# Flamingo block on one core: the first layer's second softmax tile is multiplied by VectorE instead of GpSimd

## The chip, the cores and the metric

The kernel runs on one core of one Trainium2 chip. The metric is the device time of one execution in microseconds (us); lower is better. TensorE is called PE, VectorE DVE, ScalarE ACT, GpSimd POOL and the queue that issues most loads SP, as in the profile. PEld is PE's weight load.

## The reference

Two layers of gated cross-attention with a feed-forward net each, over 16 batch items of 256 tokens by 256 features (`x`), with 77 context rows per item. The first layer's attention is the part that the change touches:

```python
Q = (q @ W_q).reshape(b, sq, H, DK).transpose(0, 2, 1, 3)        # q = layernorm(x), H = 16 heads, DK = 16
scores = jnp.einsum('bhqd,bhkd->bhqk', Q, K) / jnp.sqrt(jnp.float32(DK))
scores = jnp.where(mask, scores, jnp.float32(-1000000000.0))
attn = jax.nn.softmax(scores, axis=-1)                            # over 77 keys
out = jnp.einsum('bhqk,bhkd->bhqd', attn, V)
x = x + jnp.tanh(g_xattn[0]) * (out @ W_o)
x = x + jnp.tanh(g_ffn[0])   * L0_ffn(layernorm(x))               # fp4-quantised gated FFN, 704 wide
x = x + jnp.tanh(g_xattn[1]) * L1_xattn(layernorm(x))             # 16 heads of 64, rotary, layer norms
x = x + jnp.tanh(g_ffn[1])   * L1_ffn(layernorm(x))               # butterfly FFN, 1024 wide
```

## The kernel before

The outer loop runs over the 16 batch items. One item's tokens make two tiles of 128 tokens (t = 0 and 1). The work on an item is cut into named steps: `a_...` are steps of the first layer, `b_...` of the second. Each engine has a list of its own, written out by hand (`ORDER_PE`, `ORDER_DVE`, `ORDER_ACT`, `ORDER_POOL`, `ORDER_SP`), of the steps that it does in one turn of the loop. A number behind a step says how many items back it works: in `a_d1:1` the step `a_d1` works on item i-1 while `a_m1:0` works on item i. So three items are in flight. Engines wait for one another by semaphores that count up. Items 0 and 1 begin among the preparation of weights (`BEGIN_...`), turns 0 to 2 are written out, turns 3 to 15 are a hardware loop (`Fori`), and three more turns empty the pipeline.

The first layer's softmax for one tile holds 16 heads by 77 keys, 1232 values on each of 128 partitions, in a part of the array `AR` called `pa`. Step by step:

- `a_s{t}` (PE): scores into `psA`. `a_s{t}` (DVE, L1521 and L1523): maximum and subtraction. `a_s{t}` (ACT, L775): exponential.
- `a_m{t}` (DVE, function `total`): sum over the keys (`sm`, L1532) and its reciprocal (`rl`, L1534), which counts up semaphore `a.rl`.
- `a_n{t}` (POOL, function `share`, L615): multiplies the tile by the reciprocal in place and counts up `a.pn`.
- `a_pt0` to `a_pt2` (PE) transpose tile 0 in groups of 4, 4 and 2 blocks of 128x128, `a_pt3` to `a_pt5` those of tile 1. The groups alternate between the two banks `A0` and `A1` of `psB`. ACT copies each group out (`a_pt{n}`, L650, semaphore `a.pt`). From the third group on, PE waits until the copy of the group two before is done, since it needs that bank again.
- `a_o` (PE): probabilities times values. Then `b_fT:2`, `a_y0`, `a_y1`.

One more wait matters. The bank `A1` also holds the result of the feed-forward net's second product (`a_d{t}`) of the item before. DVE's `a_d1:1` (L1538, `xb<-psB,tg,x`) reads it and adds it to the residual; it counts up `a.x2`. The second transposed group `a_pt1` is the first to write that bank again, so it waits for `a.x2`: `if n < 2 ...: pe.wait_ge((a.hqT, a.x2)[n], T * i)`.

The relevant parts of the lists before:

```python
ORDER_DVE = ( ... "a_s1:0 a_m0:0 b_y1:2 a_m1:0 a_d1:1 b_fst:2 b_st:1 b_fnm:2 b_nm:1 a_y0:0 a_y1:0 ..." )
ORDER_PE  = ( ... "b_y10:2 b_y11:2 a_d10:1 a_d11:1 a_pt0:0 a_pt1:0 a_pt2:0 a_pt3:0 a_pt4:0 a_pt5:0 a_o:0 b_fT:2 a_y0:0 ..." )
ORDER_SP  = "a_k:0 a_x:0 b_k:1 b_v:1 a_v:0 b_y:2 "
```

`b_fst:2` and `b_st:1` take the layer norm's statistics (L1502, L1506) and the variance plus epsilon (`ve_g` at L1678, `ve_b` at L1648); POOL makes the inverse root (L581); `b_fnm:2` and `b_nm:1` normalise (L1511). `a_T` transposes the next item's normalised tokens (`xn_a`), for which SP's `a_x` has loaded `xa`.

Of the kernel before, what the change touches and what calls it, by code (L numbers as in the profile page):

```python
# [11 lines left out]
ALU = mybir.AluOpType  # L12
# [4 lines left out]
K = 77  # L17
T, C = S // P, D // P
# [31 lines left out]
def bc(ap, dim, n):  # L50

    wide = ap.unsqueeze(dim)
    shape = list(wide.shape)
    shape[dim] = n
    return wide.broadcast_to(tuple(shape))


class Chain:


    def __init__(self, eng, sem, per):
        self.eng, self.sem, self.per, self.base, self.n = eng, sem, per, 0, 0
# [17 lines left out]
class SemaphoresA:  # L80


    def __init__(self, sem):
        self.ve = sem("a_ve")
        self.rstd = sem("a_rstd")
        self.xn = sem("a_xn")
        self.T_ps = sem("a_T_ps")
        self.xT = sem("a_xT")
        self.q_ps = sem("a_q_ps")
        self.qT = sem("a_qT")  # L90
        self.s_ps = sem("a_s_ps")
        self.sub = sem("a_sub")
        self.p = sem("a_p")
        self.rl = sem("a_rl")
        self.pn = sem("a_pn")
        self.pt_ps = sem("a_pt_ps")
        self.pt = sem("a_pt")
        self.ot_ps = sem("a_ot_ps")
        self.ot = sem("a_ot")
        self.y_ps = sem("a_y_ps")  # L100
        self.x1 = sem("a_x1")
        self.g_ps = sem("a_g_ps")
        self.gu_ps = sem("a_gu_ps")
        self.th = sem("a_th")
        self.h = sem("a_h")
        self.hq = sem("a_hq")
        self.hqT_ps = sem("a_hqT_ps")
        self.hqT = sem("a_hqT")
        self.d_ps = sem("a_d_ps")
        self.x2 = sem("a_x2")  # L110
        self.fve = sem("a_fve")
        self.frstd = sem("a_frstd")
        self.xq = sem("a_xq")
        self.fT_ps = sem("a_fT_ps")
        self.fT = sem("a_fT")
        self.k_in = sem("a_k_in")
        self.v_in = sem("a_v_in")
# [40 lines left out]
def flamingo_kernel(nc, x, ctxt, lens, mask, g_xattn, g_ffn, w_q0, w_k0, w_v0, w_o0, w_gate, w_up, w_down,  # L158
# [4 lines left out]
    with es:  # L163
        def sb(name, shape, dt=F32):
            return es.enter_context(nc.sbuf_tensor(name, list(shape), dt))
# [48 lines left out]
        nm0, sm0, rl0 = (sb(n, [P, T, H]) for n in ("nm0", "sm0", "rl0"))  # L214
# [105 lines left out]
        pa4 = [pa[:, t, :, 0:QH * K].rearrange("p r (h k) -> p r h k", k=K) for t in range(T)]  # L320
# [37 lines left out]
        a, b = SemaphoresA(sem), SemaphoresB(sem)  # L358
# [215 lines left out]
        @block.gpsimd  # L574
        def _(pool):
            nc.gpsimd.memset(half[:, :], -0.5).then_inc(c_half, 1)
            pool.wait_ge(c_half, 1)

            def rsqrt(ready, done, i, out_, in_, rows=P, cols=T):
                pool.wait_ge(ready, i + 1)  # L580
                nc.gpsimd.tensor_tensor(out_[0:rows, 0:cols], in_[0:rows, 0:cols], half[0:rows, 0:cols],  # L581
                                        ALU.pow).then_inc(done, 1)

            def kv():
                rsqrt(kv_var, kv_rstd, 0, rs_k, ve_k, P, NT)

            def adds():
                pool.wait_ge(c_tanh, 1)
                pool.wait_ge(bvo_ev, 1)
                nc.gpsimd.tensor_tensor(dnb[:, :], dnb[:, :], bcon[:, :], ALU.add).then_inc(pool_adds, 1)  # L590
                nc.gpsimd.tensor_scalar(add1[:, :], add1[:, :], tg[:, 1:2], None, ALU.mult).then_inc(pool_adds, 1)
                pool.wait_ge(pool_adds, 2)
                nc.gpsimd.tensor_scalar(add2[:, :], dnb[:, :], tg[:, 3:4], None, ALU.mult).then_inc(pool_adds, 1)
                pool.wait_ge(pool_adds, 3)

            def a_st(i):
                rsqrt(a.ve, a.rstd, i, rs_a, ve_a)

            def a_fst(i):
                rsqrt(a.fve, a.frstd, i, rs_f, ve_f)  # L600

            def b_st(j):
                rsqrt(b.ve, b.rstd, j, rs_b, ve_b)
                if isinstance(j, int) and j == 0:
                    pool.wait_ge(pre_ev, E["dB"] + 4)
                nc.gpsimd.tensor_tensor(xr[:, :, :], xb[:, :, :], bc(add1[:, :], 1, T), ALU.add).then_inc(b.xr, 1)

            def b_fst(j):
                rsqrt(b.fve, b.frstd, j, rs_g, ve_g)
                nc.gpsimd.tensor_tensor(x3r[:, :, :], x3[:, :, :], bc(add2[:, :], 1, T), ALU.add).then_inc(b.x3r, 1)  # L610

            def share(s, rl, p_, t):
                def piece(i):
                    pool.wait_ge(s.rl, T * i + t + 1)
                    nc.gpsimd.tensor_tensor(p_[t], p_[t], bc(rl[:, t, :].rearrange("p (r h) -> p r h", r=4), 3, K), ALU.mult).then_inc(s.pn, 1)  # L615
                return piece

            def b_r(g):
                def piece(j):
                    pool.wait_ge(b.rt, G * j + g + 1)  # L620
                    nc.gpsimd.tensor_tensor(q1[:, g, 0, :], rt[:, g % 2, 0], rt[:, g % 2, 1], ALU.add)
                    nc.gpsimd.tensor_tensor(q1[:, g, 1, :], rt[:, g % 2, 2], rt[:, g % 2, 3], ALU.subtract).then_inc(b.q, 1)
                return piece

            schedule(pool, BEGIN_POOL, ORDER_POOL, {"a_st": a_st, "a_fst": a_fst, "b_st": b_st, "b_fst": b_fst, **{f"b_r{g}": b_r(g) for g in range(G)},
                           **{f"a_n{t}": share(a, rl0, pa4, t) for t in range(T)},
                           **{f"b_n{t}": share(b, rl1, pb4, t) for t in range(T)}}, {"kv": kv, "adds": adds})


# [232 lines left out]
        def _(pe):  # L862
# [3 lines left out]
            def tr(out_, in_, rows=P):  # L866
                return nc.tensor.transpose(out_, in_, ident[0:rows, 0:rows])  # L867
# [235 lines left out]
            def a_pt(n):  # L1103
                t, (m0, m1) = n // len(GROUPS), GROUPS[n % len(GROUPS)]

                def piece(i):
                    if n < 2 and not (isinstance(i, int) and i == 0):
                        pe.wait_ge((a.hqT, a.x2)[n], T * i)
                    pe.wait_ge(a.pn, T * i + t + 1)
                    if n >= 2:  # L1110
                        pe.wait_ge(a.pt, 2 * len(GROUPS) * i + n - 1)
                    flat = pa[:, t, :, :].rearrange("p r n -> p (r n)")
                    for m in range(m0, m1):
                        last = tr((A0, A1)[n % 2][:, (m - m0) * P:(m - m0 + 1) * P], flat[:, m * P:(m + 1) * P])
                    last.then_inc(a.pt_ps, 1)
                return piece
# [181 lines left out]
            both = range(T)  # L1298
# [14 lines left out]
        def _(dve):  # L1313
            V = nc.vector
            pre = Chain(dve, pre_dve, 0)

            def chain(name, per):
                return Chain(dve, sem("v_" + name), per)
# [206 lines left out]
                    st.end()  # L1525
                return piece

            def total(s, st, sm, rl, p_, t):
                def piece(i):
                    dve.wait_ge(s.p, T * i + t + 1)  # L1530
                    st.at(T * i + t)
                    st.did(V.tensor_reduce(out=sm[:, t, :].rearrange("p (r h) -> p r h", r=4), in_=p_[t], axis=AX_X, op=ALU.add))  # L1532
                    st.sync()
                    V.reciprocal(rl[:, t, :], sm[:, t, :]).then_inc(s.rl, 1)  # L1534
                return piece

            def residual(dst, bank, gate, src, done):
# [3 lines left out]
            c_ast, c_anm, c_ashare = chain("a_st", 4), chain("a_nm", 1), chain("a_share", 1)  # L1541
# [142 lines left out]
            def b_c(t):  # L1684
                def piece(j):
# [6 lines left out]
            both = range(T)  # L1692
# [2 lines left out]
                           "b_fst": b_fst, "b_fnm": b_fnm,  # L1695
                           **{f"a_s{t}": top(a, c_atop, nm0, pa4, t) for t in both},
                           **{f"b_s{t}": top(b, c_btop, nm1, pb4, t) for t in both},
                           **{f"a_m{t}": total(a, c_ashare, sm0, rl0, pa4, t) for t in both},
                           **{f"b_m{t}": total(b, c_bshare, sm1, rl1, pb4, t) for t in both},
                           **{f"a_y{t}": a_y(t) for t in both},  # L1700
                           **{f"a_gu{n}": a_gu(n) for n in range(4)}, **{f"a_hq{t}": a_hq(t) for t in both}, **{f"a_he{t}": a_he(t) for t in both}, **{f"a_hr{t}": a_hr(t) for t in both},
# [25 lines left out]
BEGIN_POOL = (  # L1727
    "a_st kv a_n0 a_n1 a_fst a_st@1 a_n0@1 a_n1@1 adds")
BEGIN_SP = (
    "loads k0_0 k0_1 k0_2 k0_3 a_x k0_4 loads2 v0o k0_5 k0_6 k0_7 loads3 a_k v1_0 k1_0 a_v up k1_1 v1_1 v1_2 k1_2 "  # L1730
    "k1_3 k1_4 lno a_x@1 v1_3 v1_4 a_v@1 dn k1_5 k1_6 v1_5 v1_6 v1_7 v1_8 k1_7 k1_8 k1_9 k1_10 v1_9 w1q a_k@1 k1_11 "
# [14 lines left out]
    "a_oT:0 b_fT:2 b_T:1 b_e0:2 a_fT:0 a_gu0:0 b_e1:2 a_gu1:0 b_e2:2 b_e3:2 b_s0:1 a_gu2:0 b_s1:1 a_gu3:0 b_pt0:1 "  # L1746
    "b_pt1:1 b_pt2:1 b_pt3:1 b_pt4:1 b_pt5:1 ")
ORDER_POOL = (
    "b_st:2 a_fst:1 b_r0:2 b_r1:2 b_r2:2 b_r3:2 b_n0:2 b_n1:2 a_st:0 a_n0:0 a_n1:0 b_fst:2 ")
ORDER_SP = (  # L1750
    "a_k:0 a_x:0 b_k:1 b_v:1 a_v:0 b_y:2 ")

# [46 lines left out]
```

## Time and profile before

| | us |
|---|---|
| median of 3 runs | 1378.38 |
| lowest, highest | 1375.13, 1380.36 |
| the profiled execution, its own time | 1380.16 |
| its span, first to last instruction | 1378.4 |
| PE busy | 1291.0 (94%) |
| DVE busy | 1049.6 (76%) |
| ACT busy | 495.4 (36%) |
| POOL busy | 325.9 (24%) |

The profile describes one execution. Its own time is 1.8 us above its span, and 1.8 us above the median of the three runs. The engines' clock share for PE was 0.978 in the mean; in the loop it is 1.00. A long busy time does not say that an engine sets the end; the order of events around a wait does, and that is read from the time line.

### The profile page before, as it was taken

How to read it: one execution, taken by the hardware profiler on the slowest of the kernel's cores; microseconds unless marked ns; L12 is line 12 of the kernel's file. 1: busy time of each engine (PE TensorE's matmuls, PEld its weight loads, DVE VectorE, ACT ScalarE, POOL GpSimd, SP SyncE). 2: the span in 40 equal slices, each digit the busy share in tenths (PEclk: the TensorE clock that was granted, in tenths of full speed). 3: DMA queues.
4: the chain of work that ended last, by engine and by line, in shares of the span. 5: the costliest groups of instructions: out<-in, count | busy, mean ns of one | idle time of the engine just before them, and what ended most of it. 6: DMA issues, size and time to landing. Idle time of an engine off the chain costs nothing.

```text
span 1378.4 us, 24120 instructions
## 1 busy us (share of the span) xinstructions
PE 1291.0 (94%) x8852; PEld 975.3 (71%) x8852; DVE 1049.6 (76%) x2022; ACT 495.4 (36%) x900; POOL 325.9 (24%) x297
## 2 busy tenths in 40 slices
PE   6788997999999999999999999999999999999887
PEld 5464675677777777777868677777777777777665
DVE  5587886878787878788887878787888887878531
ACT  4342231333343434334343434343434343343231
POOL 0010003141413223232322221314131322322120
PEclk9799998999999999999999999999999999999989
DMA  9827431101010101010010101010101010100000
GB/s 209 183 71 186 121 122 41 22 0 43 1 41 1 31 10 30 11 30 11 8 33 0 41 0 41 0 41 0 41 0 40 1 30 11 30 11 17 10 9 8
DMA packets 95572, 52.93 MB, mean 38 GB/s; under 512 B 66321, under 2 KB 90177, under 8 KB 95282
## 3 DMA queue, kind: packets, MB, share of 16 engines
q1 hardware_dynamic: 91442, 49.26, 14.8%
q10 hardware_dynamic: 4096, 3.22, 0.8%
q8 instruction: 21, 0.34, 0.1%
q14 instruction: 13, 0.11, 0.0%
HBM read 32.28 MB, written 20.18 MB: 38 GB/s over the span
## 4 chain that ended last, share of the span: by engine, by line
PE 70%; DVE 12%; issue 5%; DMA 5%; ACT 4%; SPq 2%; POOL 1%; DVEq 0%; ACTq 0%; POOLq 0%
PE psB L864 41%; PE psA L864 21%; PE psB L867 6%; DVE sm L1532 3%; DMA xa<-in_x 3%; ACT AR L650 2%; DVE AR L1523 2%; DVE nm L1521 2%; ACT AR L775 1%; PE psA L867 1%; DVE XB L1538 1%; DMA scr_v<-v 1%; POOL AR L615 1%; DMA xb<-in_L_xattn_W_v 1%; DMA scr_v<-xb 1%
## 5 line engine op out<-in xcount | busy, mean ns | idle before, releaser
L615 POOL TENSOR_TENSOR AR<-AR,rl 128x1232 f32<-128x1232 f32 x64 | 143.3, 2249 | 621.7 <-DVE rl L1534 621.7
L650 ACT ACTIVATE AR<-psB 77x512 f32<-77x512 f32 (+2 forms) x256 | 135.0, 565 | 189.4 <-PE psB L867 152.0
L867 PE MATMUL psB<-ident,AR 128*77 128x128 f32 (+2 forms) x1024 | 152.0, 285 | 22.9 <-ACT AR L650 14.2
L867 PEld LDWEIGHTS psB<-ident,AR 128*77 128x77 f32 (+2 forms) x1024 | 112.1, 145 | 74.3 <-ACT AR L650 34.7
L864 PE MATMUL psB<-wo,AR 128*128 128x256 f32 x640 | 149.1, 384 | 1.7
L864 PEld LDWEIGHTS psB<-wo,AR 128*128 128x128 f32 x640 | 117.9, 190 | 22.7 <-ACT AR L650 5.1
L775 ACT ACTIVATE AR<-AR 128x1232 f32<-128x1232 f32 x64 | 78.8, 1231 | 150.7 <-DVE AR L1523 150.7
L864 PE MATMUL psB<-AR,wexp 128*128 128x256 f32 x512 | 121.0, 386 | 0.7 <-ACT AR L650 0.7
L864 PE MATMUL psB<-wcon,AR 128*128 128x256 f32 x512 | 117.3, 382 | 0.9 <-ACT AR L843 0.9
L1521 DVE TENSOR_REDUCE nm<-psA 128x16 f32<-128x1232 f32 x64 | 91.1, 1423 | 31.0 <-PE psA L864 31.0
L864 PE MATMUL psA<-xT_b,wq 128*128 128x256 f32 x512 | 113.1, 379 | 0.0
L1662 DVE SCALAR_TENSOR_TENSOR AR<-psA,bq,rope 128x256 f32<-128x256 f32 x256 | 104.7, 475 | 6.5 <-PE psA L864 5.7
L864 PEld LDWEIGHTS psB<-AR,wexp 128*128 128x128 f32 x512 | 97.2, 195 | 15.9 <-ACT AR L650 1.1
L864 PEld LDWEIGHTS psB<-wcon,AR 128*128 128x128 f32 x512 | 95.9, 190 | 17.2 <-ACT AR L843 1.3
L864 PEld LDWEIGHTS psA<-xT_b,wq 128*128 128x128 f32 x512 | 100.3, 196 | 10.3 <-issue 0.2
L809 ACT ACTIVATE AR<-psB 128x352 f32<-128x352 f32 x64 | 29.7, 464 | 197.3 <-PE psB L864 197.3
L1532 DVE TENSOR_REDUCE sm<-AR 128x16 f32<-128x1232 f32 x64 | 91.5, 1430 | 6.2 <-ACT AR L775 6.0
L864 PE MATMUL psB<-wd_T,AR 128*128 128x256 f32 (+1 forms) x384 | 94.3, 387 | 0.0
L1523 DVE TENSOR_TENSOR AR<-psA,nm 128x1232 f32<-128x1232 f32 x64 | 92.2, 1441 | 2.2
L864 PE MATMUL psB<-wg_T,xT_a 128*128 128x352 f32 x256 | 89.3, 472 | 1.4 <-DVE AR L1607 0.7
L864 PE MATMUL psB<-wu_T,xT_a 128*128 128x352 f32 x256 | 87.2, 464 | 0.0
L864 PEld LDWEIGHTS psB<-wd_T,AR 128*128 128x128 f32 (+1 forms) x384 | 70.2, 189 | 19.0 <-issue 10.6
(163 smaller groups left out, 1984.6 us busy)
## 6 DMA issues: line engine op xcount, KB each, us to landing
scr_k<-AR SPq DMA_DIRECT2D x24, 308.0 KB, 3.0
v<-scr_v SPq DMA_DIRECT2D x16, 308.0 KB
kr<-scr_k SPq DMA_DIRECT2D x16, 308.0 KB, 3.6
xa<-in_x SPq DMA_DIRECT2D x16, 256.0 KB, 3.0
out<-XB SPq DMA_DIRECT2D x16, 256.0 KB, 2.2
scr_v<-v SPq DMA_DIRECT2D x12, 256.0 KB, 3.5
kp<-scr_k SPq DMA_DIRECT2D x16, 154.0 KB, 2.9
scr_v<-xb SPq DMA_DIRECT2D x6, 256.0 KB, 3.0
```

The lines of the kernel that those rows point to most:

```text
L615: nc.gpsimd.tensor_tensor(p_[t], p_[t], bc(rl[:, t, :].rearrange("p (r h) -> p r h", r=4), 3, K), ALU.mult).then_inc(s.pn, 1)
L650: nc.scalar.activation(dst, src, ACT.Copy).then_inc(s, 1)
L775: nc.scalar.activation(p_(t), p_(t), ACT.Exp).then_inc(s.p, 1)
L809: nc.scalar.activation(th[:, n % 2, :], A0[:, 0:HB], ACT.Tanh, scale=0.5).then_inc(a.th, 1)
L864: return nc.tensor.matmul(out_, lhsT, rhs, start=start, stop=stop, skip_group_check=True)
L867: return nc.tensor.transpose(out_, in_, ident[0:rows, 0:rows])
L1521: st.did(V.tensor_reduce(out=m4, axis=AX_X, op=ALU.max, negate=True, in_=scores4))
L1523: V.tensor_tensor(p_[t], scores4, bc(m4, 3, K), ALU.add).then_inc(s.sub, 1)
L1532: st.did(V.tensor_reduce(out=sm[:, t, :].rearrange("p (r h) -> p r h", r=4), in_=p_[t], axis=AX_X, op=ALU.add))
L1538: V.scalar_tensor_tensor(out=dst, in0=bank[:, 0:D], scalar=tg[:, gate:gate + 1], in1=src, op0=ALU.mult, op1=ALU.add).then_inc(done, 1)
L1662: last = V.scalar_tensor_tensor(out=rt[:, g % 2, f], in0=Sc[g][:, e * S:(e + 1) * S], scalar=bq1[:, g, e:e + 1], in1=rope[:, r, :], op0=AL ...
```

## The change

Tile 1 of the first layer is now multiplied by DVE, in `a_m1`, right behind its reciprocal. The step `a_n1` leaves POOL's list. Tile 0 stays with POOL. A new semaphore `a.pd` counts DVE's multiplications; PE's `a_pt3` to `a_pt5` wait for it instead of `a.pn`, and the counts of `a.pn` and `a.rl` go up by one per item instead of two. The second layer (`b_m`, `b_n`) is as before. No data movement by DMA changes.

```diff
             def share(s, rl, p_, t):
                 def piece(i):
-                    pool.wait_ge(s.rl, T * i + t + 1)
+                    pool.wait_ge(s.rl, (T * i + t + 1) if s is b else (i + 1))
                     nc.gpsimd.tensor_tensor(p_[t], p_[t], bc(rl[:, t, :].rearrange("p (r h) -> p r h", r=4), 3, K), ALU.mult).then_inc(s.pn, 1)
                 return piece
...
-                           **{f"a_n{t}": share(a, rl0, pa4, t) for t in range(T)},
+                           "a_n0": share(a, rl0, pa4, 0),
...
-                    pe.wait_ge(a.pn, T * i + t + 1)
+                    pe.wait_ge((a.pn, a.pd)[t], i + 1)
                     if n >= 2:
                         pe.wait_ge(a.pt, 2 * len(GROUPS) * i + n - 1)
...
-            def total(s, st, sm, rl, p_, t):
+            def total(s, st, sm, rl, p_, t, scale=False):
                 def piece(i):
                     dve.wait_ge(s.p, T * i + t + 1)
-                    st.at(T * i + t)
+                    st.at((T * i + t) if s is b else (3 * i + t))
                     st.did(V.tensor_reduce(out=sm[:, t, :].rearrange("p (r h) -> p r h", r=4), in_=p_[t], axis=AX_X, op=ALU.add))
                     st.sync()
-                    V.reciprocal(rl[:, t, :], sm[:, t, :]).then_inc(s.rl, 1)
+                    if scale:
+                        st.did(V.reciprocal(rl[:, t, :], sm[:, t, :]))
+                        st.sync()
+                        V.tensor_tensor(p_[t], p_[t], bc(rl[:, t, :].rearrange("p (r h) -> p r h", r=4), 3, K), ALU.mult).then_inc(s.pd, 1)
+                    else:
+                        V.reciprocal(rl[:, t, :], sm[:, t, :]).then_inc(s.rl, 1)
                 return piece
...
-                           **{f"a_m{t}": total(a, c_ashare, sm0, rl0, pa4, t) for t in both},
+                           "a_m0": total(a, c_ashare, sm0, rl0, pa4, 0), "a_m1": total(a, c_ashare, sm0, rl0, pa4, 1, True),
...
 BEGIN_POOL = (
-    "a_st kv a_n0 a_n1 a_fst a_st@1 a_n0@1 a_n1@1 adds")
+    "a_st kv a_n0 a_fst a_st@1 a_n0@1 adds")
...
 ORDER_POOL = (
-    "b_st:2 a_fst:1 b_r0:2 b_r1:2 b_r2:2 b_r3:2 b_n0:2 b_n1:2 a_st:0 a_n0:0 a_n1:0 b_fst:2 ")
+    "b_st:2 a_fst:1 b_r0:2 b_r1:2 b_r2:2 b_r3:2 b_n0:2 b_n1:2 a_st:0 a_n0:0 b_fst:2 ")
```

How this moves instructions, in the hardware loop. First DVE, from the tile 0 sum to the statistics of `b_fst:2`; a wait stands in brackets. Before:

```order
L1532 TENSOR_REDUCE sm<-AR 128x16 [waits a_p]
L1534 RECIPROCAL rl<-sm 128x16 [waits v_a_share]
L1538 SCALAR_TENSOR_TENSOR xb<-psB,tg,x 128x256 [waits a_d_ps,b_xn,b_xr]
L1502 BN_STATS st_g<-XB 128x6 [waits b_x3]
L1502 BN_STATS st_g<-XB 128x6
```

The same place after the change:

```order
L1533 TENSOR_REDUCE sm<-AR 128x16 [waits a_p]
L74 REGISTER_ALU
L1536 RECIPROCAL rl<-sm 128x16 [waits v_a_share]
L74 REGISTER_ALU
L1538 TENSOR_TENSOR AR<-AR,rl 128x4x308 [waits v_a_share]
L1544 SCALAR_TENSOR_TENSOR xb<-psB,tg,x 128x256 [waits a_d_ps,b_xn,b_xr]
L1503 BN_STATS st_g<-XB 128x6 [waits b_x3]
```

The multiplication now stands between the reciprocal and the residual `xb` of `a_d1:1` (L1538 before, L1544 after; after the change L1538 is the multiplication).

PE at the same place, from the second transposed group to the second product. Before:

```order
L867 MATMUL psB<-ident,AR 128x128 [waits a_pn,a_x2]
L867 MATMUL psB<-ident,AR 128x128 x3
L1111 ISA [waits a_pn]
L867 MATMUL psB<-ident,AR 128x128 [waits a_pt]
L867 MATMUL psB<-ident,AR 128x128
L1109 REGISTER_ALU
L1111 REGISTER_ALU [waits a_pn]
L867 MATMUL psB<-ident,AR 128x128 [waits a_pt]
L867 MATMUL psB<-ident,AR 128x128 x3
```

After:

```order
L868 MATMUL psB<-ident,AR 128x128 [waits a_pn,a_x2]
L868 MATMUL psB<-ident,AR 128x128 x3
L1112 ISA [waits a_pn]
L868 MATMUL psB<-ident,AR 128x128 [waits a_pt]
L868 MATMUL psB<-ident,AR 128x128
L1112 REGISTER_ALU [waits a_pd]
L868 MATMUL psB<-ident,AR 128x128 [waits a_pt]
L868 MATMUL psB<-ident,AR 128x128 x3
```

PE's instructions and their order are the same; only the semaphore of `a_pt3` and later is another. `a_pt1` still waits for `a_x2`, which the residual on DVE counts up. POOL loses its second L615 of 128x4x308 and nothing else.

## Rows read from the trace of the kernel before

**Rows 1.** Page, chain that ended last; then one loop turn in the windows view.

```profile
PE 70%; DVE 12%; issue 5%; DMA 5%; ACT 4%; SPq 2%; POOL 1%; DVEq 0%; ACTq 0%; POOLq 0%
...
715.00:788.00 73.00, 70.73 (x521) 54.35 (x520) 58.74 (x112) 27.48 (x49) 19.81 (x19) 1.00 0.08 19
```

**Rows 2.** Waits, weight loads: total us, times, longest us.

```profile
PEld psB L867 <- DVE xb L1538: 3.4, 14, 0.2
```

**Rows 3.** Time line, DVE: start us, duration us, work, count, idle before and releaser.

```profile
713.88 0.48 DVE L1538 SCALAR_TENSOR_TENSOR XB<-psB,tg,XB 128x256 f32<-128x256 f32 x1
714.27 1.42 DVE L1532 TENSOR_REDUCE sm<-AR 128x16 f32<-128x1232 f32 x1
715.73 0.25 DVE L1534 RECIPROCAL rl<-sm 128x16 f32<-128x16 f32 x1
716.53 0.48 DVE L1538 SCALAR_TENSOR_TENSOR xb<-psB,tg,x 128x256 f32<-128x256 f32 x1 [0.54 <-PE psB L864]
...
718.00 0.53 DVE L1678 TENSOR_SCALAR ve_g<-mv_g 128x2 f32<-128x2 f32 x1
...
720.47 0.72 DVE L1511 TENSOR_SCALAR XB<-XB,mv_g,rs_g 128x256 f32<-128x256 f32 x2
723.59 0.73 DVE L1511 TENSOR_SCALAR XB<-xb,mv_b,rs_b 128x256 f32<-128x256 f32 x2 [2.40 <-PE psB L867]
```

**Rows 4.** Time line, POOL, the two multiplications of the first layer.

```profile
714.04 2.25 POOL L615 TENSOR_TENSOR AR<-AR,rl 128x1232 f32<-128x1232 f32 x1 [20.56 <-DVE rl L1534]
...
716.25 2.25 POOL L615 TENSOR_TENSOR AR<-AR,rl 128x1232 f32<-128x1232 f32 x1
```

**Rows 5.** Time line, PE and ACT, the transposed groups of the same item.

```profile
717.07 0.66 PE L867 MATMUL psB<-ident,AR 128*128 128x128 f32 x4
...
717.76 0.60 ACT L650 ACTIVATE AR<-psB 128x512 f32<-128x512 f32 x1
...
718.63 1.09 PE L867 MATMUL psB<-ident,AR 128*128 128x128 f32 x8 [0.44 <-ACT AR L650]
...
719.32 0.60 ACT L650 ACTIVATE AR<-psB 128x512 f32<-128x512 f32 x1 [0.69 <-PE psB L867]
...
719.97 0.44 PE L867 MATMUL psB<-ident,AR 128*128 128x128 f32 x2 [0.25 <-ACT AR L650]
...
722.83 0.66 PE L867 MATMUL psB<-ident,XB 128*128 128x128 f32 x4
```

**Rows 6.** Groups by line and form, DVE: busy us, mean ns, idle before.

```profile
L1523 DVE TENSOR_TENSOR AR<-psA,nm 128x1232 f32<-128x1232 f32 x64 | 92.2, 1441 | 2.2
...
L1333 DVE TENSOR_TENSOR AR<-AR,rc 128x704 f32<-128x704 f32 x32 | 28.5, 892 | 1.0
...
L1339 DVE TENSOR_SCALAR AR<-AR 128x704 f32<-128x704 f32 x32 | 16.9, 527 | 1.1
```

**Rows 7.** Time line: one DVE sum beside POOL's multiplication, and later alone.

```profile
88.19 2.25 POOL L615 TENSOR_TENSOR AR<-AR,rl 128x1232 f32<-128x1232 f32 x1 [62.46 <-DVE rl L1534]
...
89.85 0.92 DVE L1419 TENSOR_TENSOR AR<-AR 128x308 f32<-128x308 f32 x1
...
199.44 0.48 DVE L1419 TENSOR_TENSOR AR<-AR 128x308 f32<-128x308 f32 x1
```

**Rows 8.** Time line, SP, DVE and PE, the next item's input up to `a_T`.

```profile
761.32 0.47 SPq L510 DMA_DIRECT2D xa<-in_x  x1
...
764.65 0.75 DVE L1502 BATCH_NORM_STATS2 st_a<-xa 128x6 f32<-128x256 f32 x2 [0.73 <-DMA xa<-in_x]
...
767.96 0.65 PE L867 MATMUL psB<-ident,xn_a 128*128 128x128 f32 x4 [0.58 <-DVE xn_a L1511]
```

**Rows 9.** Time line: items 0 and 1 on DVE, item 2 on PE.

```profile
114.09 0.48 DVE L1419 TENSOR_TENSOR AR<-AR 128x308 f32<-128x308 f32 x1 [3.85 <-DMA scr_k<-AR]
...
208.79 0.42 DVE L1425 TENSOR_TENSOR add<-psB,add 128x256 f32<-128x256 f32 x1 [1.03 <-PE psB L864]
...
281.83 1.09 PE L867 MATMUL psB<-ident,AR 128*128 128x128 f32 x8 [0.30 <-POOL AR L615]
```

More of the change, by code:

```diff
@@ L95, in __init__ @@
         self.pn = sem("a_pn")
+        self.pd = sem("a_pd")
         self.pt_ps = sem("a_pt_ps")
```

## The prediction

> **What bounds the kernel now.** I read the page first: the chain that ended last lies 70% on PE, and one loop turn of 73 us has 70.7 us of PE work, against 58.7 of DVE and 19.8 of POOL [rows 1]. So PE is the bound in nearly every stage, and what counts is what PE waits for. The list of waits then says that 14 times, once for each of items 2 to 15, a weight load of the transposes waited 0.24 us for `xb` at L1538, DVE's residual of `a_d1:1` [rows 2]. That is `a_pt1`, the second transposed group, which needs the bank that this residual empties. Last I read the time line around the change, on all engines, for one item of the steady loop (716 to 724 us).
>
> There DVE ends the tile 1 sum at 715.69, makes the reciprocal from 715.73 to 715.98, is idle until PE has ended the product of `a_d11`, and does the residual from 716.53 to 717.01 [rows 3]. POOL multiplies tile 0 from 714.04 to 716.29 and tile 1 from 716.25 to 718.50 [rows 4]. PE starts `a_pt1` at 717.07, right behind the residual; ACT copies that group from 717.76 to 718.36; PE starts `a_pt3` at 718.63 [rows 5]. `a_pt3` needs two things: the copy (718.36) and tile 1's multiplication (718.50). The row names ACT, but the later of the two is POOL's, and in item 2 the profile names POOL there itself [rows 9]. So POOL's second multiplication is what `a_pt3` waits for, by a small margin: an ACT copy that ends at 719.92 lets PE go on at 719.97 [rows 5], 0.05 later, so without POOL `a_pt3` could start at 718.36 + 0.05 = 718.41. That is 0.22 us, all that there is to gain here.
>
> **What the change costs.** It takes 2.25 us off POOL and puts a multiplication on DVE, between the reciprocal and the residual that PE waits for. Step by step:
>
> 1. Start. DVE left 0.04 us between the sum and the reciprocal that needs it [rows 3]. The multiplication needs the reciprocal, so it starts at 715.98 + 0.04 = 716.02.
> 2. Duration. No row shows this operation on DVE. The nearest has the same 1232 values and a broadcast second input, the subtraction L1523: 1.44 us, with its first input in PSUM. With both inputs in SBUF, L1333 takes 0.892 us for 704 values; scaled as a whole that is 1.56, an upper bound, since its fixed part is scaled too [rows 6]. I take 1.44.
> 3. Meeting POOL. At 716.02 POOL still multiplies tile 0, until 716.29: 0.27 us of overlap. The trace has such a meeting [rows 7]. A DVE sum of two SBUF inputs takes 0.48 us alone; started at 89.85, while POOL's same multiplication ran until 90.44, it took 0.92. An overlap of 0.59 cost 0.44: DVE gets going about 0.15 us short of the overlap. Here 0.27 - 0.15 = 0.12 us. The multiplication ends at 716.02 + 1.44 + 0.12 = 717.58.
> 4. Residual. An operation that needs nothing of the one before starts about 0.09 us before its end (714.27 against 713.88 + 0.48) [rows 3]. The residual starts at 717.58 - 0.09 = 717.49 instead of 716.53: 0.96 us late. PE's product, for which it waited before, is long done.
> 5. `a_pt1` starts 0.96 late, at 718.03, and takes 0.66. ACT's copy follows 0.03 later, as it does now (717.73 to 717.76), and takes 0.60: it ends at 719.32. `a_pt3` starts 0.05 later, at 719.37, by the bank alone, since tile 1 has been ready since 717.58. That is 719.37 - 718.63 = 0.74 us later than now. The 0.22 us from POOL are in this: they are what is left of 0.96.
> 6. From there PE, ACT, PE run one behind the other up to `a_o`, so all of it moves by 0.74.
>
> What is queued behind the multiplication on DVE: the statistics `b_fst:2`, `b_st:1`, for whose roots POOL waits, and the normalisation that ends at 721.19 (720.47 + 0.72), while PE takes up its result at 722.83 [rows 3, 5]. 1.6 us of cover for about 0.6 us of delay: the variance step L1678, which takes 0.53 us from 718.00 and ends with POOL's work at 718.50, no longer meets it. I count that at nothing, as PE doesn't wait for it. The next step, `b_nm:1`, now idles 2.40 us for PE [rows 3], and moves with PE. No DMA is issued, moved or passed by the change.
>
> Does the loop give the 0.74 us back later? The only other longer wait of PE in a turn is 0.58 us for `xn_a` in `a_T` [rows 8]. It hangs on a chain, SP's load of `xa` at 761.32, DVE's statistics at 764.65. SP issues that load behind `b_y:2`, whose wait is for this turn's last work; so the chain starts after the delay and moves with it. Nothing that starts before 716 and ends late enough to hide the delay is left.
>
> Items 2 to 15 have this pattern [rows 2]: 14 x 0.74 = 10.4 us. Item 0: DVE is up to 1.5 us late among the preparation, and idles 3.85 us for a DMA at 114.09; item 1: DVE idles 1.03 us for PE at 208.79, behind the residual [rows 9]. I count both at nothing, and at 1.5 us each without this cover.
>
> **Sum.** The profiled execution took 1380.16 us by itself, which would become 1390.6. It lies 1.8 us above the median of the runs; against the median it is 1378.38 + 10.4 = 1388.8, say 1389.
>
> **Bounds of the unknown costs.** If the meeting with POOL costs nothing, the shift is 0.62 us and the time 1378.38 + 8.7 = 1387.1. If the multiplication only begins when POOL ends, at 716.29, it costs 0.27 instead of 0.12: 0.89 us, 12.5 in all, 1390.9. The duration of 1.56 would add 0.12 us per item, 1.7 in all. I take 0.12 since the trace shows that very meeting with the same POOL instruction [rows 7].
>
> The full block is also a rule. The Trainium skill, page "SBUF — State Buffer", section "Who interferes with whom", says that a VectorE instruction with two SBUF inputs contends with a GpSimd instruction that reads SBUF, and that the one that comes second waits until the first is done. By the rule taken to the letter the sum would be the 1390.9 above. The trace agrees that there is a wait (0.44 us), and shows it 0.15 us shorter than the overlap [rows 7].
>
> **Rivals.**
>
> - *Full block by POOL*, as above: 1390.9 us. For it: the meeting exists in the trace. Against: the measured meeting cost 0.44 for 0.59 [rows 7]. Chance 0.2. Its opposite, no cost of the meeting: 1387.1, chance 0.1.
> - *The delay is swallowed later.* If the load of `xa` kept its own time, PE's 0.58 us wait in `a_T` would shrink by as much and 0.16 us per item would stay: 2.2 us, 1380.6, no measurable change. For it: the wait exists [rows 8]. Against: the load is issued behind this turn's last step. Chance 0.08.
> - *The multiplication is much cheaper than L1523.* L1339 handles 704 values in 0.527 us where L1333 takes 0.892 [rows 6]; at this ratio 1232 values would take 0.85, the residual would start 0.37 late and `a_pt3` 0.15: 2.1 us, 1380.5. Against: it has a constant as its second operand, all rows with two tensors go at the slower pace. Chance 0.03.
> - *The other side: POOL's release decides.* `a_pt3` waits for POOL until 718.50; if the residual were not late, it would start 0.22 us earlier, 14 x 0.22 = 3.1 us less: 1375.3. This decides if the multiplication ends by about 716.6, so that the residual still starts at 716.53: it would have to take under 0.6 us. It begins to win when the residual is less than 0.22 us late, that is below about 0.7 us. For it: the profile does name POOL as the releaser in item 2. Against: every two-tensor row of this size costs 1.44. Chance 0.02.
>
> **How the numbers follow.** The forecast itself (0.12 us for the meeting, 1389) has a chance of 0.57; with the two bounds of the meeting 0.87 lie between 1387 and 1391. The three runs of the kernel before spread from 3.3 us below to 2.0 above their median, so a median can lie 2 us off; the range is 1385 to 1393, which leaves the swallowed, the cheap and the faster case outside. A difference under 0.5% (6.9 us) can't be told from no change. Slower by more than that: 0.87, less a little for the spread, 0.85. Within 0.5%: the cases of 1375.3, 1380.5 and 1380.6, and the spread, 0.13. Faster by over 0.5%: no case gives it; 0.02 for what I overlook.
>
> **What would show it.** In the profile after: the wait of `a_pt1`'s weight load for `xb` grows from 0.24 to about 1.2 us, 14 times; the new L1538 on DVE takes 1.5 to 1.6 us in items 2 to 15; `a_pt3` starts 0.05 us behind ACT's copy, never behind `a.pd`; the variance step at `ve_g` falls from 0.53 to about 0.17; POOL's multiplications are 48 instead of 64; a turn of the loop grows by about 0.7 us. I am wrong if the multiplication takes less than 1 us, if the residual doesn't sit directly behind it, or if the wait in `a_T` shrinks by as much as the one before `a_pt1` grows.

## The result, and the profile after

The kernel after the change took **1397.05 us** (median of 4 runs, 1395.87 to 1399.6) beside 1377.41 for the kernel before (4 runs, 1375.13 to 1380.36): a ratio of 1.0131, interval 1.0098 to 1.0163. It is slower, as forecast, but by 19.6 us and not by 10.4, and outside the range of 1385 to 1393. In the later, larger comparisons the same kernel came out 0.8%, 1.2% and 1.2% slower. One execution of the kernel before (1438.65 us, in the third of these) ran in a slower state of the chip and is left out of every figure here.

The profiled execution took 1395.87 us by itself, with a span of 1394.0 and a mean granted clock of 0.971. Its page, busy time by engine, the chain that ended last and the granted clock in 40 slices:

```profile
PE 1300.2 (93%) x8852; PEld 983.3 (71%) x8852; DVE 1067.9 (77%) x2038; ACT 496.9 (36%) x900; POOL 290.7 (21%) x281
...
PEclk9899998999999999999999999999999999999978
...
PE 63%; DVE 17%; issue 8%; DMA 5%; ACT 4%; SPq 3%; POOL 0%; DVEq 0%; POOLq 0%; ACTq 0%
```

DVE's share of the last chain went from 12% [rows 1] to 17%. The time line of DVE, item 8, which answers to [rows 3]:

```profile
712.85 1.42 DVE L1533 TENSOR_REDUCE sm<-AR 128x16 f32<-128x1232 f32 x1
714.30 0.25 DVE L1536 RECIPROCAL rl<-sm 128x16 f32<-128x16 f32 x1
714.59 1.57 DVE L1538 TENSOR_TENSOR AR<-AR,rl 128x1232 f32<-128x1232 f32 x1
716.08 0.47 DVE L1544 SCALAR_TENSOR_TENSOR xb<-psB,tg,x 128x256 f32<-128x256 f32 x1
...
717.53 0.17 DVE L1684 TENSOR_SCALAR ve_g<-mv_g 128x2 f32<-128x2 f32 x1
```

The multiplication now stands between the reciprocal and the residual L1544, and the residual no longer waits for anything but it. POOL, which answers to [rows 4], has one multiplication for this layer and not two:

```profile
712.61 2.25 POOL L616 TENSOR_TENSOR AR<-AR,rl 128x1232 f32<-128x1232 f32 x1 [20.56 <-DVE rl L1540]
```

PE and ACT at the same place, which answers to [rows 5]; the bracket is the idle time ahead of a row and its releaser:

```profile
715.00 0.63 PE L868 MATMUL psB<-ident,AR 128*128 128x128 f32 x4
716.61 0.87 PE L868 MATMUL psB<-ident,AR 128*128 128x128 f32 x6 [0.97 <-DVE xb L1544]
...
717.30 0.60 ACT L651 ACTIVATE AR<-psB 128x512 f32<-128x512 f32 x1 [1.03 <-PE psB L868]
...
717.95 1.09 PE L868 MATMUL psB<-ident,AR 128*128 128x128 f32 x8 [0.47 <-ACT AR L651]
```

PE ends `a_pt0` at 715.63 and stands still for 0.97 us until the residual lets `a_pt1` start at 716.61; `a_pt3` starts at 717.95, 0.05 behind ACT's copy (717.90). In the list of waits of the weight loads this is the row that answers to [rows 2]:

```profile
PEld psB L868 <- DVE xb L1544: 17.4, 15, 1.2
```

It was 3.4 us in 14 waits, it is 17.4 in 15; item 1 now has it too.

**Where the time went.** I cut both spans at the start of `a_o` (the layer's output product) of item 1 and of item 15: a head, items 2 to 15, and a tail. In the windows view (stretch, length, busy time by engine with counts, granted clock, DMA share, GB/s), before:

```profile
0.00:212.75 212.75, 181.02 (x788) 121.57 (x789) 155.47 (x335) 74.65 (x149) 17.04 (x17) 0.94 0.61 149
212.75:1231.14 1018.39, 982.54 (x7213) 752.47 (x7213) 824.22 (x1553) 378.19 (x675) 280.17 (x253) 0.99 0.08 19
1231.14:1378.40 147.26, 127.47 (x852) 101.24 (x852) 69.96 (x135) 42.53 (x76) 28.67 (x29) 0.92 0.04 10
```

and after:

```profile
0.00:207.11 207.11, 181.46 (x788) 123.29 (x788) 158.04 (x337) 75.39 (x149) 12.90 (x15) 0.95 0.60 154
207.11:1240.58 1033.47, 985.22 (x7212) 755.04 (x7213) 840.03 (x1567) 378.62 (x675) 249.23 (x239) 0.99 0.08 19
1240.58:1394.00 153.42, 133.49 (x852) 104.92 (x852) 69.80 (x135) 42.92 (x76) 28.53 (x29) 0.88 0.03 10
```

Head -5.6, items 2 to 15 +15.1, tail +6.2: together, within rounding, the 15.6 us between the two spans. The head is no gain of the change: another execution of the kernel before has a head of 208.5 (`e8_before`, below). In the tail the instructions and their counts are the same (852 matmuls), and the clock is 0.88 where it was 0.92: if time at half clock counts half, 12% of 153.4 less 8% of 147.3 is 6.6 us, which is enough for the whole difference. And in the loop the median turn is 73.64 us against 72.80, 0.84 longer, or 11.8 for 14; something more makes it 15.1. The turns show what:

```profile
646.74:720.29 73.55, 70.71 (x521) 54.45 (x521) 60.07 (x113) 27.50 (x49) 17.83 (x18) 1.00 0.08 19
720.29:794.64 74.35, 71.66 (x520) 55.24 (x521) 60.15 (x113) 27.54 (x49) 18.50 (x19) 0.98 0.08 19
...
784.00:791.50 7.50, 6.12 (x31) 4.53 (x29) 7.32 (x15) 2.38 (x4) 2.31 (x2) 1.00 0.00 0
791.50:798.30 6.80, 6.15 (x43) 3.37 (x44) 2.46 (x8) 1.83 (x5) 3.91 (x4) 0.50 0.00 0
798.30:805.00 6.70, 6.62 (x34) 5.75 (x35) 4.22 (x13) 4.34 (x7) 0.71 (x1) 1.00 0.00 0
```

The first turn has the full clock. The second ends 0.80 us later, and from 791.5 to 798.3 PE was granted half its clock (0.50, that is 1.2 GHz and not 2.4). PE's rows just there, in the trace of the kernel after:

```profile
788.66 0.63 PE L868 MATMUL psB<-ident,AR 128*128 128x128 f32 x4
790.26 0.88 PE L868 MATMUL psB<-ident,AR 128*128 128x128 f32 x6 [0.97 <-DVE xb L1544]
791.60 2.49 PE L868 MATMUL psB<-ident,AR 128*128 128x128 f32 x10 [0.47 <-ACT AR L651]
```

Ten transposes take 2.49 us where eight took 1.09 and two 0.44 at the full clock. The fall begins at 791.52, 1.3 us behind the end of the new wait (790.26). It happened twice in items 2 to 15 of this trace (791.5 and 1088.5), and not once at this place in the trace of before.

The trace of before is not free of half clock between the two cuts, though. It has one stretch, ahead of item 2's transposes, that begins 0.9 us behind an idle time of PE of 3.47 us:

```profile
228.70:238.90 10.20, 7.85 (x56) 5.17 (x51) 6.37 (x8) 2.18 (x3) 0.00 (x0) 0.50 0.01 2
```

Every trace has this stretch, 14 to 16 us behind the first cut; it is 10.2 us long, and 13.7 in `e3_fill`, `e4_again` and `e10_after5`. Below, "fall" means a further one, behind item 2's first transposes or later.

### The profile page after: what moved, and what is told of

It reads as the page before. It is cut to its first block, busy times and chain, and to the rows that moved or that the text cites. A ratio compares the mean times of both kernels' runs of the same rounds, so it can differ in the third digit from the quotient of the medians.

```text
span 1394.0 us, 24094 instructions
## 1 busy us (share of the span) xinstructions
PE 1300.2 (93%) x8852; PEld 983.3 (71%) x8852; DVE 1067.9 (77%) x2038; ACT 496.9 (36%) x900; POOL 290.7 (21%) x281
## 4 chain that ended last, share of the span: by engine, by line
PE 63%; DVE 17%; issue 8%; DMA 5%; ACT 4%; SPq 3%; POOL 0%; DVEq 0%; POOLq 0%; ACTq 0%
PE psB L865 35%; PE psA L865 21%; DVE sm L1533 6%; PE psB L868 5%; DVE nm L1522 3%; DMA xa<-in_x 3%; ACT AR L651 2%; DVE AR L1524 2%; ACT AR L776 1%; PE psA L868 1%; DVE XB L1544 1%; DMA scr_v<-v 1%; DMA xb<-in_L_xattn_W_v 1%; DVE xb L1544 1%; SPq L519 1%
## 5 line engine op out<-in xcount | busy, mean ns | idle before, releaser
L616 POOL TENSOR_TENSOR AR<-AR,rl 128x1232 f32<-128x1232 f32 x48 | 108.0, 2249 | 604.8 <-DVE rl L1540 604.8
L651 ACT ACTIVATE AR<-psB 77x512 f32<-77x512 f32 (+2 forms) x256 | 135.3, 566 | 208.5 <-PE psB L868 168.7
L865 PEld LDWEIGHTS psA<-xT_b,wq 128*128 128x128 f32 x512 | 100.4, 196 | 10.2
```

Source lines behind the costliest of these rows:

```text
L651: nc.scalar.activation(dst, src, ACT.Copy).then_inc(s, 1)
L865: return nc.tensor.matmul(out_, lhsT, rhs, start=start, stop=stop, skip_group_check=True)
```

## Experiments

Two theories stood against each other. **Direct and clock:** the residual comes late, PE waits 0.97 us for it, and that longer wait sometimes costs PE its clock for a while as well; both together make the loss. **Rivals:** the loss beyond 10.4 us lies in the multiplication itself (its traffic beside POOL's, its cost to what is queued behind it on DVE), or in the chance of the runs. Ten runs were made, on three occasions beside the kernel before. For each profile I give the length of items 2 to 15 cut as above, and the falls in them.

**`e1_behind`: the multiplication behind the residual.** The same work stays on DVE, but as a step of its own behind `a_d1`:

```diff
             def total(s, st, sm, rl, p_, t, scale=False):
...
-                        st.sync()
-                        V.tensor_tensor(p_[t], p_[t], bc(rl[:, t, :]...), ALU.mult).then_inc(s.pd, 1)
...
+            def a_k1(i):
+                dve.wait_ge(c_ashare.sem, 3 * i + 3)
+                V.tensor_tensor(pa4[1], pa4[1], bc(rl0[:, 1, :]...), ALU.mult).then_inc(a.pd, 1)
...
-    "b_fst:2 ...
+    "a_k1:0 b_fst:2 ...
```

> The changed kernel, with the multiplication of tile 1 still on VectorE but one step later: behind the residual of a_d1:1 that PE waits for. My theory (the whole loss comes from that residual being late, directly and through PE's clock): a_pt1 starts right behind PE's product again, a_pt3 goes by ACT's copy alone, 0.22 us earlier than in the kernel before; 14 x 0.22 = 3 us less than before, about 1374.5 us, ratio 0.998; no stretch at half clock among items 2 to 15. Rival (the work on VectorE itself costs: its load, the meeting with POOL, the later statistics): still 10 us or more slower than before, ratio 1.007 or more.

Measured: 1375.6 us, ratio to before 0.9973 (0.9948 to 0.9997). Items 2 to 15: 1015.66 us, no fall of the clock. Its DVE and PE at item 8, and its wait:

```profile
712.23 0.25 DVE L1536 RECIPROCAL rl<-sm 128x16 f32<-128x16 f32 x1
713.02 0.48 DVE L1546 SCALAR_TENSOR_TENSOR xb<-psB,tg,x 128x256 f32<-128x256 f32 x1 [0.54 <-PE psB L865]
713.42 1.43 DVE L1543 TENSOR_TENSOR AR<-AR,rl 128x1232 f32<-128x1232 f32 x1
```

```profile
712.93 1.75 PE L868 MATMUL psB<-ident,AR 128*128 128x128 f32 x10
714.99 1.09 PE L868 MATMUL psB<-ident,AR 128*128 128x128 f32 x8 [0.30 <-DVE AR L1543]
```

```profile
PEld psB L868 <- DVE xb L1546: 3.4, 14, 0.2
```

The wait for `xb` is the 3.4 us of before [rows 2] again, PE goes from `a_pt0` to `a_pt1` without a break, and the loss is gone. DVE has the same multiplication and POOL is as free as in the change. So the place does the harm, not the work.

One detail was forecast otherwise: `a_pt3` does not go by ACT's copy alone. The row names DVE's multiplication, which ends at 714.85, 0.14 us ahead of it, and PE's wait there is 0.30 us where it was 0.44 [rows 5]. From the start of `a_pt0` to the start of `a_o` an item takes 4.38 us; before it took 4.52. So 0.14 of the 0.22 us came back.

**`e2_late`: only the delay.** The kernel before, POOL's multiplication kept, with an operation of no use, about as long as the multiplication, behind the reciprocal of tile 1:

```diff
+                    if s is a and t == 1:
...
+                        V.tensor_reduce(out=idle_out[:, :], in_=idle_in[:, :].broadcast_to((P, IDLE)), axis=AX_X, op=ALU.add)
```

> The kernel before (POOL multiplies both tiles), with one VectorE operation added that nobody needs: a sum over one value repeated 1480 times, behind the reciprocal of tile 1, sized so that the residual of a_d1:1 starts 0.96 us late, as in the changed kernel. My theory (only the late residual counts): a_pt3 is 0.74 us late per item, 10.4 us, and PE's clock falls in some items as in the changed kernel: 1388 to 1397 us, ratio 1.008 to 1.014. Rival (it matters who multiplies): near 1378.

Measured: 1388.94 us, ratio 1.0075 (1.0048 to 1.0101). Items 2 to 15: 1025.75 us, median turn 73.40, no fall in this trace. Its rows of DVE, PE's wait and the wait in the list:

```profile
714.15 0.25 DVE L1538 RECIPROCAL rl<-sm 128x16 f32<-128x16 f32 x1
714.32 1.64 DVE L1543 TENSOR_REDUCE idle_out<-idle_in 128x1 f32<-128x1480 f32 x1
715.88 0.47 DVE L1547 SCALAR_TENSOR_TENSOR xb<-psB,tg,x 128x256 f32<-128x256 f32 x1
```

```profile
716.40 0.87 PE L871 MATMUL psB<-ident,AR 128*128 128x128 f32 x6 [0.92 <-DVE xb L1547]
```

```profile
PEld psB L871 <- DVE xb L1547: 16.6, 15, 1.2
```

A late residual by itself, with nothing moved, costs 7.4 us of the loop (1025.75 less 1018.39) and 0.75% of the time. The 9.2 us over the median of before are close to the 9.9 that the changed kernel lost in the same comparison (`e4_again`). The stretch from `a_pt0` to `a_o` tells it more exactly, as it hardly differs between items without a fall: 4.52 us before, 5.28 in the changed kernel, 5.23 here. So the late residual alone makes 0.71 of the 0.76 us, 9.9 in 14 items. The rest of a turn took 68.35 us before and 68.20 here; between the four traces of the changed kernel it differs as much (68.25 to 68.39). The move off POOL and the data of the multiplication are not needed for most of the loss. PE's wait was nearly as long as in the change (0.92 us for 0.97) and the clock did not fall, which was expected to happen in some items: after such a wait a fall is possible, not certain.

**`e3_fill` and `e5_fill2`: PE kept at work in the wait.** The changed kernel, with matmuls into a bank that nobody reads ahead of `a_pt1`, 4 and 2 of them:

```diff
+                    if n == 1 and not (isinstance(i, int) and i < 2):
+                        pe.wait_ge(a.sub, T * i + T)
+                        for _ in range(FILL):
+                            mm(Sc[3][:, 0:D], ident[:, :], wo0[:, 0, :], True, True)
```

> The changed kernel, with four matmuls of 128x256 that nobody needs (identity times a weight, into a bank of psA that is free) between a_pt0 and a_pt1 of items 2 to 15, to keep PE busy for 0.86 us of its wait for the residual. Theory: PE's falls to half clock among items 2 to 15 come from this wait; with it filled they are gone, and only the direct 0.74 us per item stays: 1387 to 1391 us in all, ratio 1.007 to 1.010. Rival (the falls have another cause, or the direct cost is not 0.74): the falls stay, time near 1397, ratio 1.014.

Measured, with 4: 1397.85 us, ratio 1.0136 (1.0096 to 1.0175). Items 2 to 15: 1035.28, no fall, but a median turn of 74.03:

```profile
717.16 0.63 PE L869 MATMUL psB<-ident,AR 128*128 128x128 f32 x4
717.62 1.89 PE L866 MATMUL psA<-wo,ident 128*128 128x256 f32 x8
719.35 0.82 PE L869 MATMUL psB<-ident,AR 128*128 128x128 f32 x6
```

The four fill matmuls appear as eight passes and take 1.89 us, longer than the wait of 0.97, so they hold up `a_pt1` themselves (0.4 us a turn). That is 7 us above what was expected of it. There was no fall, but the run doesn't tell what the falls cost. With 2:

> As e3_fill, with two fillers instead of four. The trace of e3_fill shows each as two passes of 0.22 us, so four took 1.73 us, more than the wait, and held a_pt1 up by 0.6 us more. Two take 0.86 us and fit into the wait. Theory (half clock among items 2 to 15 follows from PE's wait; the direct cost is 0.74 us per item): a turn takes 73.6 us as in the changed kernel, no stretch at half clock among items 2 to 15, ratio 1.006 to 1.009 whatever the chip. Rival (the clock falls for another reason): falls there in the profile, as in the changed kernel on the same chip.

Measured: 1390.09 us, ratio 1.0086 (1.0045 to 1.0127), where the changed kernel in the same comparison had 1.0119. Now the filling fits:

```profile
643.15 0.63 PE L869 MATMUL psB<-ident,AR 128*128 128x128 f32 x4
643.61 1.03 PE L866 MATMUL psA<-wo,ident 128*128 128x256 f32 x4
644.75 0.87 PE L869 MATMUL psB<-ident,AR 128*128 128x128 f32 x6
```

```profile
208.68:1237.10 1028.42, 991.95 (x7269) 762.07 (x7269) 840.03 (x1567) 378.48 (x675) 249.39 (x239) 1.00 0.08 19
1237.10:1384.30 147.20, 127.47 (x852) 101.22 (x852) 69.83 (x135) 42.59 (x76) 28.55 (x29) 0.92 0.04 10
```

The median turn is 73.59, as in the changed kernel (73.61 to 73.69 in its four traces), and there was no fall: 1028.42 us. That is the direct cost alone, 10.0 us over the kernel before (1018.39), 11.1 over `e8_before` (1017.36).

**`e4_again`, `e7_after`, `e10_after5`: the changed kernel again; `e8_before`: the kernel before again.** Nothing is edited. They tell what is chance.

> The changed kernel once more, unchanged, on this chip: does the clock fall among items 2 to 15 again, and how often? Theory (the falls belong to the longer wait of PE): 1 to 3 falls of some 7 us each there, 2.5 us lost each, time 1394 to 1399, ratio 1.012 to 1.016. Rival (chance in one profile): none, and a time near 1389.

> The changed kernel once more, beside e8_before, to see where the 9 us lie by which its first measurement (ratio 1.013) exceeds the second (1.008): each execution lists its mean clock. Theory (time = a base + half of the time at half clock): the base of this kernel is 10 us above that of before in every execution, and the rest is time at half clock, which differs from chip to chip and execution to execution. Rival: a part of the change's cost that depends on something else, so that executions of like clock still differ by more than 3 us from base plus clock.

> The changed kernel beside it on the same chip, for the direct comparison and a fourth trace of it. Theory: falls to half clock among items 2 to 15 again, two to four of them, items 2 to 15 take 1029 us plus those falls, ratio 1.008 to 1.013, and 1.010 to 1.015 times e9_behind5. Rival (the falls were chance): none, 1.0075.

> The kernel before, unchanged, for a second trace of it: ratio 1.000. By theory no stretch at half clock among items 2 to 15, since PE's wait for the residual is 0.24 us there; items 2 to 15 take 1018 us as in the first trace; what differs is the time ahead of item 1's values product and behind item 15's, where DMA and the clock decide. Rival (falls in the loop are chance): one or more there.

Items 2 to 15 in the windows view, in this order, a fence each:

```profile
206.52:1236.87 1030.35, 984.21 (x7213) 755.20 (x7213) 840.27 (x1567) 378.26 (x675) 249.67 (x240) 0.99 0.08 19
```

```profile
208.78:1243.88 1035.10, 988.05 (x7213) 756.40 (x7213) 839.99 (x1567) 378.50 (x675) 248.99 (x239) 0.99 0.08 19
```

```profile
206.69:1238.81 1032.12, 984.91 (x7213) 755.08 (x7213) 840.23 (x1567) 378.27 (x675) 249.12 (x239) 0.99 0.08 19
```

```profile
208.47:1225.83 1017.36, 982.42 (x7212) 752.87 (x7212) 824.21 (x1553) 378.22 (x675) 280.15 (x253) 0.99 0.08 19
```

| kernel | time, us | ratio to before (interval) | falls in items 2 to 15 | tail, us |
|---|---|---|---|---|
| after, first trace | 1397.05 | 1.0131 (1.0098 to 1.0163) | 2 of 6.8 us | 153.4 |
| `e4_again` | 1389.67 | 1.0082 (1.0055 to 1.0109) | 3 of 3.4 us | 146.5 |
| `e7_after` | 1394.58 | 1.0119 (1.0069 to 1.0168) | 3 of 6.8 us | 152.6 |
| `e10_after5` | 1395.02 | 1.0123 (1.0085 to 1.0161) | 3.4 and 6.8 us | 150.8 |
| `e8_before` | 1377.8 | 1.0007 (0.9977 to 1.0037) | none | 146.3 |

All four traces of the changed kernel have falls, ten in all, and each begins 1.3 to 1.6 us behind the wait for `xb`; which items they hit differs. Neither trace of the kernel before has one. `e4_again` was expected to take 1394 to 1399 us and took 1389.67; its falls were shorter than expected. Over the 1028.4 of `e5_fill2` the falls cost 5.1, 1.9, 6.7 and 3.7 us, 4.3 in the mean (the second and fourth hold the longer first stretch too). The mean clock of each run splits the rest: time less (1 - clock) x span is the time that a run would have taken without its stretches of half clock, if all in them took double. The means of that are 1346.5, 1347.7 and 1348.3 us for before on the three occasions and 1356.3, 1357.4 and 1356.6 for the changed kernel: 9.8, 9.7 and 8.3 us apart, about the direct cost, though the medians are 9.9, 17.8 and 16.6 apart. What varies most from measurement to measurement is the time at half clock.

The part taken off is of use by itself, since it covers every execution and not the traced one alone. In the mean it is 33.0, 30.2 and 30.7 us for before, 33.5, 37.3 and 38.1 for the changed kernel, and 39.4 for its first measurement. `e5_fill2`, in the same comparison as 30.2 and 37.3, has 31.0: with the wait filled the additional half clock is gone in its eight executions. `e4_again` has only 0.5 us more than before, and its 9.9 us are nearly the forecast. The reckoning is rough: half of the length is too much where PE waits within a stretch anyway. `e6_twice`, below, comes out at 18.3 us above before by it, less than the 29 (7.4 and 21.6) of its late residual.

**`e6_twice`: the delay doubled.** `e2_late` with 2960 values in place of 1480, that is the kernel before with a residual about 2.4 us late:

> As e2_late, with the added VectorE operation twice as long (2960 values instead of 1480), so 1.54 us more. Direct theory (each us that the residual comes later is a us of every item): the turn grows from 73.4 to 74.9 us, 14 x 1.54 = 21.6 us on top of e2_late, about 1410 us. If PE's wait also brings the clock down, a longer wait brings it down in more items: stretches at half clock in most of items 2 to 15, another 5 to 30 us, 1415 to 1440. Rival (the clock among those items is chance): none or one there, 1410.

Measured: 1434.42 us, ratio 1.0427 (1.0378 to 1.0476). Items 2 to 15: 1072.32, with 11 falls, ten of them 6.8 us long. Its wait, one such place, and two turns:

```profile
PEld psB L871 <- DVE xb L1547: 39.8, 15, 2.7
```

```profile
586.78 1.54 PE L871 MATMUL psB<-ident,AR 128*128 128x128 f32 x6 [2.46 <-DVE xb L1547]
```

```profile
360.27:436.58 76.31, 72.13 (x520) 55.45 (x521) 61.58 (x112) 27.51 (x49) 20.27 (x19) 0.97 0.09 19
513.32:591.62 78.30, 74.44 (x520) 56.79 (x521) 61.58 (x112) 27.55 (x49) 20.91 (x20) 0.94 0.07 18
```

The wait grew by 39.8 - 16.6 = 23.2 us, 21.6 of them in items 2 to 15 (item 1's grew from 0.5 to 2.0). Added to the 1025.75 of `e2_late` this makes 1047.4, and 1072.3 were measured: the other 25 us go with 11 falls, 2.3 us each. With a wait of 2.46 us there is a fall in most items, with one of 0.97 in 10 of 56 (four traces of 14), and with the 0.92 of `e2_late` in none of 14. Length of the wait and frequency of the fall go together.

**`e9_behind5`: `e1_behind` once more**, to see whether it beats the kernel before.

> The kernel of e1_behind again (multiplication behind the residual), with more rounds, since its gain is near what can be measured. Theory: a turn of 72.55 us against 72.80, 14 x 0.25 = 3.5 us, and no half clock among items 2 to 15: ratio 0.9975, interval below 1. Rival (e1's 0.9973 was the luck of its executions): ratio between 0.999 and 1.003.

Measured: 1379.3 us, ratio 1.0000 (0.9975 to 1.0025); items 2 to 15 took 1018.88. The expected interval below 1 did not come; this is the result that its rival gave. It is as fast as before or slightly faster, no more can be said. Its trace has one fall, and PE's wait ahead of that has nothing to do with the multiplication:

```profile
397.37 0.75 DVE L1503 BATCH_NORM_STATS2 st_a<-xa 128x6 f32<-128x256 f32 x2 [1.86 <-DMA xa<-in_x]
```

```profile
400.69 0.65 PE L868 MATMUL psB<-ident,xn_a 128*128 128x128 f32 x4 [1.72 <-DVE xn_a L1512]
```

```profile
401.60:405.00 3.40, 3.40 (x13) 2.10 (x10) 3.15 (x6) 1.95 (x4) 0.00 (x0) 0.50 0.00 0
```

The load of `xa` came late once, DVE waited 1.86 us for it, PE 1.72 for DVE, and 0.9 us later PE had half its clock for 3.4 us. So other waits of PE have falls behind them too; this is one case of it, and the 10.2 us behind an idle time of 3.47 in the trace of before are another.

## Why the prediction was wrong, step by step

- **Bound, place and sign: right.** PE waits for the residual, and the residual for the multiplication. `e1_behind` puts the multiplication behind the residual, and the loss is gone; `e2_late` delays the residual alone, and 0.71 of the 0.76 us per item are there.
- **Steps 1 to 3, start, duration and meeting with POOL: right.** The multiplication starts 0.04 us behind the reciprocal's end (714.55 to 714.59). Alone, in item 1, it takes 1.44; in item 8 it takes 1.57, for 1.44 + 0.12 = 1.56. POOL ran until 714.86, so an overlap of 0.27 cost 0.13. The Trainium skill's full block (page "SBUF — State Buffer", section "Who interferes with whom") would have made it 0.27. The trace agrees that the second one waits, and the wait is half the overlap here.
- **Steps 4 and 5: right.** The residual is 0.98 us late against the product (0.96 forecast), `a_pt3` 0.75 late against `a_pt0` (0.74) and 0.05 behind the copy. Up to `a_o` an item takes 0.76 more (5.28 for 4.52). `ve_g` fell from 0.53 us [rows 3] to 0.17, as said.
- **Number of items: nearly right.** 14 were counted; the list has 15 waits, as item 1 has one as well. I had put its cover at nothing to 1.5 us, and the head didn't grow.
- **Does the loop give it back: right that it doesn't.** The direct loss in items 2 to 15 is 10.0 to 11.1 us (`e5_fill2`) where the sum had 10.4.
- **The sum: the step that failed.** "14 x 0.74 = 10.4 us" was added to a time of which nothing else was to change. The clock of PE was part of that: the turn in [rows 1] had 1.00, and I took it as given, though the same trace held the 10.2 us of half clock behind an idle time of PE. The question that I asked about the wait was only whether later slack gives it back, not what PE's clock does after it. The missing term is 1.9 to 6.7 us in items 2 to 15 in four traces. In three of the four the tail is 3.5 to 7 us longer too, which is not tied to the change. None of the rivals had the term; they were about the block by POOL, the price of the multiplication, and what PE waits for.

The Trainium skill, page "TensorE: Matmul & The Clock Gate", section "A second HAM failure mode: psum-queue depth-cycling", tells of a kernel in which short idle times of PE between groups of matmuls made its clock go back and forth between the two levels. The traces agree: falls follow waits of 0.97 us in this kernel, and none was seen where two matmuls fill the wait.

**What stays open.** The falls in the loop are tied to the wait by their place, 1.3 to 1.6 us behind it, and by runs in which it was filled (none in 28 items), doubled (11 in 14), and taken away (one in 28, behind another wait). The 14 items of `e5_fill2`, where the filling fits, would be without a fall by chance alone in about 6 traces of 100, at the rate of 10 in 56; together with the mean over its eight executions that is good evidence, not proof. Why the clock falls in one item and not in the next, no run shows. The tail is not tied to the wait. Its instructions are unchanged, it took 150.8 to 153.4 us in three traces of the changed kernel and 146.5 in the fourth; but `e9_behind5` has 152.7, `e2_late` 150.7 and `e5_fill2` 147.2, so it is neither bound to the change nor excluded from it. Whether the changed kernel only meets the longer half clock there more often, would take many more traces. The first comparison (1.0131) also had the highest ratio of the four for this kernel; the other three have 1.0082 to 1.0123, so part of its 19.6 us is chance: 1.0082 times 1377.4 would have been 1388.7, inside the range, 1.0123 times it 1394.3.

## What to carry to other kernels

Work that moves to an engine costs what is queued behind it there, if the engine that bounds the kernel waits for that: put it behind the step that is waited for, not behind the step whose result it happens to use; here the same instruction is free one place later. And a new wait of PE is not priced by its length alone: look in the trace for what the granted clock does after PE's waits, and add that as a term, or at least as the upper end of the range.

## What the runs showed of the hardware

- PE's clock fell to half, 1.2 GHz, for 3.4 or 6.8 us, after a wait of 0.97 us with transposes on either side. In 14 items it did so 2 or 3 times with a wait of 0.97, 11 times with 2.46, never in one trace with 0.92. A fall cost 0.6 to 2.5 us in the mean of a trace, less than half its length; PE was not busy all through such a stretch (6.15 us of 6.80 above).
- Which items it hits differs from execution to execution of the same kernel (791.5 and 1088.5 us in one, 277.9, 574.9 and 1018.6 in another), and the time at half clock makes up most of the spread: the single runs of the kernel before lay between 1371.2 and 1383.6 on one occasion, 12.4 us apart, and 6.8 apart without it.
- A DVE multiplication beside POOL's waits for about 0.15 us less than the overlap: 0.13 for 0.27 in item 8, and in item 2, 0.18 for 0.32.
